# Two entanglement growths by a partition-shifting DMA and VectorE instead of TensorE, the input added by VectorE, and a new program order on every engine

### Which function is being tuned?

```python
for depth in range(3):
    ctrl = |state[head h]|**2                       # heads 0..6
    rot  = cos(theta/2)*state[h+1] + sin(theta/2)*exp(i*phi)*conj(state[h+1])
    new[h] = ctrl*rot + (1 - ctrl)*state[h+1]       # h = 0..6; head 7 stays
```

### Which lines change?

Five things are changed.

1. Both growths leave TensorE. SyncE's queue issues a DMA that copies the summed squares `sqx` from each head's partitions to the next head's in `sqy` (`shift_first`: 112 partitions of 4 KB; `shift_last`: 96 partitions, and 16 for the head that moved). VectorE then makes `z = a*sqy + 1` for x and for y (two `tensor_scalar` of 128x1024, into `xy2`) and multiplies the states with it (two `tensor_tensor` of 128x1024). The four 128x128 matrices are replaced by four columns of `cols`, made at the start.
2. The input is added by VectorE (`add_out`: `yacc += ps_t`) in place of the identity product and ScalarE's copy.
3. As z lies in `xy2`, `copy_proj(far)` now waits for `d2_ready` of block n, the end of the second growth.
4. For the first two groups the blocks are combined 1, 2, 3 and 4 steps after the last tile.
5. The programs of all engines are in a new order: the parts of a step are spread over the slots anew, tile work is split in `first_layers` and `second_layers` (on ScalarE `hidden` and `turned_rows`), `load_mixed(k-1)` moves into slot 1 of step k, `store_mixed` to the head of the step, `value_phase` from block n to block k, and gathers are issued ahead of the step that uses them.

```diff
+            def shift_first(k):
+                sp.wait_ge(sum1_ready.sem, sum1_ready.value(k))
+                sp.dma_start(sqy[HD:C], sqx[0:NT * HD]).then_inc(first_shifted, 16)
+
+            def shift_last(k):
+                sp.wait_ge(sum2_ready.sem, sum2_ready.value(k))
+                sp.dma_start(sqy[2 * HD:C], sqx[HD:NT * HD]).then_inc(last_shifted, 16)
+                sp.dma_start(sqy[0:HD], sqx[NT * HD:C]).then_inc(last_shifted, 16)
...
-            def grown(k, g, z_psum, done):
+            def grown(k, at, z_made, done):
                 for bank in range(2):
-                    dve.wait_ge(z_psum.sem, z_psum.value(k, 2 * g + bank + 1))
-                    dve.scalar_tensor_tensor(xy1[:, bank, g, :], ps_r[:, bank, :], 1.0, xy1[:, bank, g, :],
-                                             ALU.add, ALU.mult).then_inc(done.sem, 1)
+                    dve.tensor_scalar(xy2[:, bank], sqy[:], cols[:, at + bank:at + bank + 1], 1.0,
+                                      ALU.mult, ALU.add).then_inc(z_made.sem, 1)
+                for bank in range(2):
+                    dve.wait_ge(z_made.sem, z_made.value(k, bank + 1))
+                    tt(xy1[:, bank], xy1[:, bank], xy2[:, bank], ALU.mult, done)
...
+            def add_out(k):
+                dve.wait_ge(o_psum.sem, o_psum.value(k))
+                dve.wait_ge(base_loaded.of(k), base_loaded.value(k))
+                acc = yacc[:, k % YS].rearrange("p t c -> p (t c)")
+                tt(acc, acc, ps_t[:], ALU.add, attn_added)
...
-                    act.wait_ge(xy_turned.sem, xy_turned.value(o))
-                    act.wait_ge(sq2_ready.sem, sq2_ready.value(o))
+                    act.wait_ge(d2_ready.sem, d2_ready.value(o))
...
-        combine_step[b] = min(tile_step[(g + 1) * TILES - 1] + (1, 2, 2, 3)[r], NB - 1) if b < NB - 1 else NB
+        after = (1, 2, 3, 4) if g < NG - 2 else (1, 2, 2, 3)
+        combine_step[b] = min(tile_step[(g + 1) * TILES - 1] + after[r], NB - 1) if b < NB - 1 else NB
```

More of the change, by code:

```diff
@@ L1135, in _ @@
                     copy_sums(routed)
-                tiles(k, 0, 1)
+                for b in combined_at.get(k, [])[0:1]:
+                    weigh_rows(b)
+                if exists(n) and n >= 1:
+                    control1(n)
+                    pass_first(n)
+                if exists(k):
+                    square_pattern(k)
+                hidden(k, 1)
+                turned_rows(k, 1)
                 if routed is not None:
                     router_softmax(routed)
-                if exists(n) and exists(k):
-                    control0(n)
@@ L1176, in _ @@
+                hidden(k, 6)
+                if exists(far) and far >= 1:
+                    copy_proj(far, [0])
+                turned_rows(k, 6)
+                if exists(j) and j >= 5:
+                    layer_norm(j)
+                if exists(far) and far >= 1:
+                    copy_proj(far, [1])
                 if exists(n):
                     turn_keys(n)
+                if exists(j) and j >= 5:
+                    copy_xT(j)
+                if exists(n):
                     store_states(n)
-                if exists(far):
-                    copy_proj(far, [0, 1])
+                if exists(far) and far >= 1:
+                    copy_proj(far, [2])
@@ new lines, in _ @@
+                hidden(k, 7)
+                turned_rows(k, 7)
+                if exists(far) and far >= 1:
+                    copy_proj(far, [3])
+                hidden(k, 8)
+                turned_rows(k, 8)
+                for b in combined_at.get(k, [])[2:3]:
+                    weigh_rows(b)
+                if exists(far) and far >= 1:
+                    norm_sqrt(far)
+                hidden(k, 9)
+                turned_rows(k, 9)
+                hidden(k, 10)
+                turned_rows(k, 10)
@@ L1296, in _ @@
                 combined = combined_at.get(k, [])
-                waiting = gathered_at.get(k, [])
-                if waiting:
-                    gather(waiting[0])
+                if exists(n):
+                    sum_squares(n, sq1_ready, sum1_ready)
                 scatter_part(k, 0)
+                scatter_part(k, 1)
+                for b in combined[0:1]:
+                    add_rows(b)
+                for b in combined[1:2]:
+                    gather(b)
                 if exists(n):
@@ L1718, in _ @@
             for k in STEPS:
-                o, n, j, routed = k - 1, k + 1, ln_block(k), routed_group(k)
-                if exists(n) and exists(k):
-                    norm_squares(n)
+                o, n, j, far, routed = k - 1, k + 1, ln_block(k), k + 2, routed_group(k)
+                if exists(o):
+                    clip(o, 1, 1)
+                copy_ups(k, 0, 1)
                 if routed is not None:
                     route(routed)
-                copy_ups(k, 0, 1)
-                if exists(n) and exists(k):
+                if exists(n) and n >= 1:
```

360 lines of the change are left out of this document (162 added, 198 removed).

### What does the profiler show before the change?

One profiled execution on the slowest core, in us unless ns is written; L12 is line 12 of the kernel. 1 busy time (PEld: TensorE's weight loads), 2 busy tenths in 40 slices (PEclk: granted clock), 3 DMA queues, 4 the chain that ended last, 5 costly groups with the idle time before them and its releaser, 6 DMA issues.

```text
span 1523.2 us, 28972 instructions
## 1 busy us (share of the span) xinstructions
PE 988.2 (65%) x10529; PEld 768.5 (50%) x10529; DVE 698.5 (46%) x1254; ACT 748.7 (49%) x1608; POOL 433.2 (28%) x389
## 2 busy tenths in 40 slices
PE   3454677768767776556758787376768777477351
PEld 2323555655646564454645666255555656356241
DVE  6642637354644536155354546335545544436230
ACT  3423646545544645465454555444545655455231
POOL 3063101053211302417041131416413131421055
PEclk9985988878878888777868888677869888779655
DMA  8036182733727191371824446183463737173723
GB/s 279 25 85 91 32 112 46 113 72 94 91 73 92 42 140 29 94 100 54 121 65 94 66 96 88 29 120 82 104 80 84 85 80 88 35 119 63 102 47 69
DMA packets 296364, 128.70 MB, mean 84 GB/s; under 512 B 150883, under 2 KB 277539, under 8 KB 295715
## 3 DMA queue, kind: packets, MB, share of 16 engines
q1 hardware_dynamic: 273699, 80.68, 36.4%
q10 hardware_dynamic: 14336, 29.37, 6.6%
q0 software_dynamic: 8192, 16.79, 4.0%
HBM read 65.28 MB, written 57.28 MB: 80 GB/s over the span
## 4 chain that ended last, share of the span: by engine, by line
PE 26%; issue 22%; ACT 18%; SPq 10%; POOL 8%; DVE 6%; DMA 6%; ACTq 2%; DVEq 0%; POOLq 0%
PE ps_r L798 6%; PE ps_h L634 6%; SPq L533 4%; PE ps_f L649 3%; ACT hid L1078 3%; POOL got L1270 3%; DVE xy L1646 2%; SPq L525 2%; POOL rows_in L1254 2%; DMA x_tile<-rows_in 2%; PE ps_a L719 2%; SPq L524 2%; ACT L1078 2%; PE ps_k L707 2%; ACT got L1101 2%
## 5 line engine op out<-in xcount | busy, mean ns | idle before, releaser
L634 PE MATMUL ps_h<-turned,w_up 128*128 128x128 f32 x1248 | 215.1, 327 | 151.5 <-ACT turned L1071 146.2
L634 PEld LDWEIGHTS ps_h<-turned,w_up 128*128 128x128 f32 x1248 | 194.0, 234 | 195.1 <-ACT turned L1071 161.9
L1078 ACT ACTIVATE hid<-ps_h,w_up 128x128 f32<-128x128 f32 x624 | 179.3, 372 | 126.8 <-PE ps_h L634 125.5
L1226 POOL TENSOR_TENSOR sqx<-sqx,sqy 128x512 f32<-128x512 f32 x64 | 95.5, 1513 | 419.8 <-ACT sqy L990 251.5
L798 PE MATMUL ps_r<-sqx,mats 128*128 128x512 f32 x256 | 156.1, 740 | 76.1 <-POOL sqx L1226 68.6
L649 PE MATMUL ps_f<-w_res,hid 128*128 x1248 | 197.8, 311 | 3.0 <-issue 2.4
L649 PEld LDWEIGHTS ps_f<-w_res,hid 128*128 128x128 f32 x1248 | 185.2, 227 | 5.2 <-issue 5.0
L1254 POOL DMA_INDIRECT rows_in<-xn,row_of x128 | 129.9, 1015 | 179.6 <-DVE tile_expert L1616 143.2
L1633 DVE SCALAR_TENSOR_TENSOR xy<-ps_r,xy 128x512 f32<-128x512 f32 x128 | 86.3, 688 | 189.5 <-PE ps_r L798 169.2
L1270 POOL DMA_INDIRECT got<-rows_out,row_of x112 | 108.6, 970 | 102.9 <-DMA rows_out<-turned 65.0
L719 PE MATMUL ps_a<-k_rows,q_rows 128*32 128x16 f32 x4096 | 101.0, 246 | 37.6 <-DMA k_rows<-states 34.3
(11 more groups left out here) (250 smaller groups left out, 1689.7 us busy)
## 6 DMA issues: line engine op xcount, KB each, us to landing
states<-xy ACTq DMA_DIRECT2D x32, 512.0 KB, 4.0
k_rows<-states SPq DMA_DIRECT2D x128, 128.0 KB, 7.0
x_tile<-rows_in SPq DMA_DIRECT2D x156, 64.0 KB, 2.1
rows_out<-turned SPq DMA_DIRECT2D x156, 64.0 KB
q_rows<-states SPq DMA_DIRECT2D x128, 64.0 KB, 6.4
rows_in<-v_rows SPq DMA_DIRECT2D x2, 2496.0 KB, 10.2
xn<-in_L_attn_query_dram SPq DMA_DIRECT2D x16, 256.0 KB, 3.5
xy<-xy ACTq DMA_DIRECT2D x32, 128.0 KB, 3.0
```

Source lines behind the costliest of these rows:

```text
L634: last = nc.tensor.matmul(ps_h[:, c, :], w_up[:, n % WS, c * P:(c + 1) * P], turned[:, x_turn(n) % FS, 0, :], start=True, stop=True)
L1078: act.activation(hid[:, n % 2, c, :], ps_h[:, c, :], ACT.Gelu, bias=w_up[:, n % WS, HID + c:HID + c + 1]).then_inc(hidden_ready.sem, 1)
L1226: pool.tensor_tensor(out_, a, b, op).then_inc(sig.sem, 1)
```

### How long did it take before?

| | before |
|---|---|
| median of 3 runs | 1523.35 us (1523.02 to 1526.27) |
| the profiled execution: its own time | 1524.91 us |
| its span | 1523.2 us, so 1.7 us lie around it |
| TensorE busy, products | 988.2 us, 65% |
| ScalarE busy | 748.7 us, 49% |
| VectorE busy | 698.5 us, 46% |
| GpSimd busy | 433.2 us, 28% |
| TensorE's granted clock, mean | 0.805 |

### Did it help?

Change in run time: -11.1%.

The changed kernel takes 1356.59 us (median of 4 runs, 1350.88 to 1361.09) against 1524.81 us of the kernel before beside it: a ratio of 0.889, 95% interval 0.8844 to 0.8936. Forecast were 1371 us. The profiled execution has a span of 1358.1 us and a mean granted clock of 0.784.

What follows compares the result with a forecast made beforehand. Each step was taken as a way round through all engines, TensorE close behind as a bound. Thirteen steps at 1010 us save 136, step 0 5, the end 10, the front 3: 154 off 1524.9 gives 1371 us, range 1275 to 1475.

Steps and rivals of the forecast that it cites:

- plain steps: Steps without routing or combining: 74 us each, where they took 72 to 83 before.
- routed steps: Steps with routing: 88 us against 87 before, as the second growth's sum stands behind the scatter on GpSimd.
- five tiles are loaded ahead, so TensorE should not see that: SyncE's queue: tile loads held up behind its wait for `sum1` cost TensorE nothing.
- TensorE's 12 us a block: Growth and input-add products leaving TensorE, 11.8 us per block: a plain step goes from 83 to 71 us.
- a chain of 66.5: Plain step from one block's `normalise` to the next, through all engines, summed from durations: 66.5 us.
- surcharge: Added to the plain step's summed durations: 5 us for half clock, 2 to 3 for waits between queues.
- The wait for `load_mixed` in SyncE's queue: First shift stands behind four `load_mixed` issues, some 13 us: issued about 17 us into the step, against 15.
- The second shift: Second growth's two shifts run beside `pass_last`, waiting for later `turned_states`: hidden, no time added.
- Weighing falls in the time in which ScalarE waits for the spread: Combining on ScalarE: weighing, 2.45 us, is covered; steps 5 and 9 take 75 us, step 13 takes 78.
- A: Rival: the new order takes out waits too, below 1320 us, 1307 more likely than 1243; chance 0.20.
- B: Rival: shift lands late behind `load_mixed`, holding projections, 5 to 8 us more on sixteen steps, 1450 to 1500; chance 0.19.
- C: Rival: slower, TensorE idles from slot 5 to second growth's end, clock falls to half, 1531 us; chance 0.07.

Runs made afterwards that it cites:

- e7: Changed kernel with the first five tile loads of a group ahead of `load_states` in SyncE's slot 8: 1343.20 us, ratio 0.8833.
- e12: Changed kernel with both moves, slot 8's tile loads ahead of `load_states` and routed steps' second growth sum ahead of scatter part 1: 1318.01 us, ratio 0.865.
- e1: Changed kernel with both growths back on TensorE, in the new order: 1372.43 us, ratio 0.9015.
- e2: Kernel before, old order, with only the growths moved to shift DMAs and VectorE: 1481.23 us, ratio 0.9728.
- e8: Changed kernel with GpSimd's second growth sum ahead of scatter part 1 in routed steps: 1337.55 us, ratio 0.8788.
- e3: Changed kernel with the old combining rule (1, 2, 2, 3 steps after the last tile): 1362.36 us, ratio 0.8956.
- e6: Changed kernel with the old combining rule and the old places of weighing, GpSimd's first add and second gather: 1403.62 us, ratio 0.9228.
- e4: Changed kernel with the first shift made twice, the second issued when the first has landed: 1398.61 us, ratio 0.9193.

### Why was the prediction right, and where only its total was?

**The sum by steps.** The thirteen steps took 1013.8 us (201.2 to 1215.0) where 1010 were forecast. That is closer than the terms deserve. Six plain steps (1, 4, 7, 8, 11, 12) took 438.9, a mean of 73.2 for 74: right as a mean, but they run from 65.2 to 83.0. Steps 5 and 9 took 76.9 and 75.6 for 75: right. Step 3 took 103.9 for 74: 30 us missed. The routed steps were 82.6 on average for 88 and step 13 was 70.7 for 78: 23.4 us too much. The two errors hide each other. Step 0 (61.4 for 67), the end (143.1 for 148.5) and the front (139.8 for 143) came out 14 us better than forecast; less the 3.8 us of the thirteen steps, that is about the 11 us by which the profiled execution (1359.84 us) came in under 1371.

**The missed wait.** The step of the working that failed is "five tiles are loaded ahead, so TensorE should not see that", on SyncE's queue. It holds inside a group but not at its first tile, whose loads stand in the slot themselves, here behind `load_states`. `e7` shows it: 20.1 us in that step.

Smaller waits of this kind stand in the two other steps in which a group begins, and they were not in the sum either. In step 7 the loads are behind the second shift, which waits for GpSimd's sum:

```profile
732.23 0.52 SPq L518 DMA_DIRECT2D sqy<-sqx  x1
...
733.49 2.75 SPq L481 DMA_DIRECT2D x_tile<-rows_in  x5
```

```profile
737.29 0.47 PE L638 MATMUL ps_f<-ident,x_tile 128*128 128x128 f32 x1 [11.83 <-DMA x_tile<-rows_in]
```

GpSimd had issued the last scatter of this group at 724.6, so its rows were there from about 727. Of the 11.8 us some 6 are thus the queue's (an estimate from these times, 733.5 - 727.4), and the rest is the scatter's. In step 11, where the loads stand behind the first shift and `load_values`, the wait is 7.7 us. `e7` and `e12` move the loads of slot 8 alone, and step 7 still takes 83.8 and 83.3 us in them. Loads ahead of the shifts were not tried.

**TensorE's 12 us a block.** I counted the plain step in two ways and let them confirm each other: 83 - 12 = 71, and a chain of 66.5. The first way is wrong. `e1` and `e2` show that the growth's work is worth 16 and 42 us in all, 1 and 2.6 per block. The time of a plain step was near because the chain with its surcharge had about the right length; its parts did not hold, as the next paragraph shows.

**The way round.** The first three lines are VectorE in step 8, which begins at 768.0; then come GpSimd's first sum and SyncE's shift; then VectorE's turn and second growth.

```profile
778.62 1.25 DVE L1468 BATCH_NORM_STATS2 stats<-xn 128x6 f32<-128x128 f32 x4 [10.72 <-DMA xn<-in_L_attn_query_dram]
782.86 2.85 DVE L1444 TENSOR_TENSOR xy<-ps_r,xy 128x512 f32<-128x512 f32 x4
795.09 1.42 DVE L1624 TENSOR_SCALAR xy<-sqy,cols 128x1024 f32<-128x1024 f32 x2 [1.13 <-DMA sqy<-sqx]
...
805.95 2.47 DVE L1641 SCALAR_TENSOR_TENSOR xy<-xy,cols 128x1024 f32<-128x1024 f32 x2
817.21 1.42 DVE L1624 TENSOR_SCALAR xy<-sqy,cols 128x1024 f32<-128x1024 f32 x2 [6.44 <-DMA sqy<-sqx]
```

```profile
787.84 2.76 POOL L1230 TENSOR_TENSOR sqx<-sqx,sqy 128x512 f32<-128x512 f32 x2 [45.73 <-ACT sqy L979]
```

```profile
791.21 0.52 SPq L514 DMA_DIRECT2D sqy<-sqx  x1
```

From normalise to normalise this step takes 72.4 us (767.9 to 840.3) where the chain without its surcharge was 66.5. The first shift is used 3.9 us after its issue: 4.0 was taken. `tensor_scalar` has a median of 0.75 us: 0.85 was taken. The first growth ends 30.7 us into the step, not 25.7, and not for the reason that I gave. The wait for `load_mixed` in SyncE's queue did not occur: its four issues took 4.0 us in this step, and the first shift was issued 0.6 us after its sum. The 13 us that I took for four issues was also a misreading of the earlier trace rows: its two lines of `load_mixed` overlap in time and are of the same four DMAs, which took 10.0 us in all.

```profile
749.51 9.98 SPq L533 DMA_DIRECT2D meas<-mixed_dram  x4
```

What came instead is VectorE's `layer_norm_stats`, which stands ahead of the spread: it waits 10.7 us for the load of x, issued by SyncE only after `load_states`. It stood ahead of the spread in the old order too, but behind the 206 us of waits for the mixed result, which covered the load; with `measure` moved away, that cover was gone. I had left this wait out. That the old waits covered the load is read from the two orders and from the waits (6.8 us in all for it in the loop before); no run shows it alone.

The second shift was not hidden either, which the prediction had put at nothing. GpSimd's second sum of step 8 ends at 804.60. SyncE's queue has the store of the values ahead of the shift, and this waits until the values stored before are loaded:

```profile
809.37 0.83 SPq L518 DMA_DIRECT2D sqy<-sqx  x1
810.25 2.47 SPq L519 DMA_DIRECT2D sqy<-sqx  x1
```

`pass_last` has landed at 812.1, and the growth begins at 817.21, 5.1 us later. In nine steps the second shift is issued 4.0 to 5.4 us after its sum; in them the growth begins 1.5 to 5.1 us after `pass_last` has landed. No run moves the shift alone.

So the second growth ends 53.0 us after `normalise`, where the chain had 46, and from there to the next `normalise` it is 19.4 for 20.5. The surcharge of 7 to 8 us, put in for half clock and for waits between queues, stood in step 8 for the load of x and the second shift, which it was not meant for. That the plain steps came out at 74 is in part luck.

**Routed steps.** The mechanism is shown by `e8` (13.4, 15.4 and 20.7 us of waiting ahead of the projections become 5.5, 2.5 and 8.3), its size was 5.4 us too large per step.

**Combining.** "Weighing falls in the time in which ScalarE waits for the spread": shown by `e3` against `e6`, 41 us. Step 13 was forecast at 78, 3 more than steps 5 and 9, and took 70.7, less than they do.

**Rivals.** A's argument, that the order takes out waits, is what the experiments found as the main cause, though the time stayed at the forecast. B's place is right (`e4`: a longer shift costs 42 of 67 us), but `load_mixed` did not delay the first shift: it was issued within 0.9 us of its sum in all steps but 12 and 14 (8.1 and 7.3 us; why was not followed). What came late, in nine steps, was the second shift, by less than B feared. C's fall of the granted clock occurred, 0.839 to 0.784, and did not decide.

**The signs.** Borne out: the shift landed after 3.7 us (median) and `tensor_scalar` took 0.75. Not borne out: TensorE was busy for 852 us and not near 800, as its products grew longer; VectorE for 703 and not 761, of which 27 us are `turned_states`, busy for 45.5 us after 72.3 (last section); step 3 lies above 92; ScalarE's waits before `copy_proj` (87.1 us) are shorter than those for the spread (93.5). One wait of 22.8 us for gathered rows is left, at 1295 us, past the last step.

**What stays open.** Of the order's 151 us, the place of the weighing and gathering has 41 and `measure` behind the spread 40, each measured by undoing it in the new kernel, so they need not add up exactly. Some 70 us belong to moves that were not undone one by one. Moving `layer_norm_stats`, or the load of x ahead of `load_states`, against VectorE's 115 us was not tried, nor was another place for the second shift.

### What carries over to other kernels?

Where every engine works a list in order and all wait for each other, ask of each instruction what stands behind it and when its input comes; moving one wait for a DMA behind work that is ready was worth 40 us here, and taking 147 us of products off the busiest engine 16. Two ways to reach the same number confirm each other only if both are tested: here one was a mere coincidence, and the other held as a sum while two of its waits were missing. When a queue's order is changed, look at the rare steps too (first tile of a group, routing, combining): the 38.6 us of `e12` lay in four of them.

### What did the runs show that I had not expected?

VectorE's `turned_states` took 2.279 to 2.312 us in all 32 cases before (mean 2.296). There it starts together with GpSimd's sums, released by the same event. After, in another place, the same instruction has a median of 1.272 us. By form, duration ns min/median/max:

```profile
L1641 DVE SCALAR_TENSOR_TENSOR xy<-xy,cols x32: 1271/1272/5221, 88.7 to 1251.1; 128x1024 f32<-128x1024 f32 x32
```

The traces tell the cases apart. In the changed kernel three of the 32 took longer than 1.3 us (5.22, 2.29 and 2.29), and these three are the ones that GpSimd's adds ran beside for 1.2 us or more; one add of GpSimd takes 1.27 us (median). Here are two of the three, and GpSimd:

```profile
1180.96 4.50 DVE L1641 SCALAR_TENSOR_TENSOR xy<-xy,cols 128x1024 f32<-128x1024 f32 x2
```

```profile
1180.72 3.66 POOL L1230 TENSOR_TENSOR sqx<-sqx,sqy 128x512 f32<-128x512 f32 x2
```

Of the other 29, 23 ran beside GpSimd's indirect DMAs and took 1.27 to 1.28 us all the same, as those at 805.95 above beside this one:

```profile
804.75 1.80 POOL L1274 DMA_INDIRECT got<-rows_out,row_of  x1
```

Before, all 32 ran beside an add. In `e2`, with the old order, 30 did and took 2.02 to 2.37 us; the two that did not, at 1021.9, took 1.28.

So the new order also gave back 2 us per block by parting VectorE from GpSimd's adds, the reverse of what I feared for the new `tensor_scalar`, of which only two of 64 were long (1.60 and 1.75 us, beside adds). The Trainium skill (SBUF — State Buffer, SBUF: two separate sides) names the shared port pair that would do this. The trace agrees: about 1 us more beside an add of 1.27 us, and nothing beside an indirect DMA.
